# Image embedding stage: written-out steps, centred weights, tables stored by GpSimd, whole-image loads

## The edit

The loops of the image stage are written out for all 56 steps. The projection's weights are centred over their 192 outputs, and their first row is replaced by the centred bias, against a constant 1 in the normalised tile; so the result of a step comes without a mean, and VectorE multiplies it by the gain as it takes it and scales it with one operation per row. A step's result lies in PSUM with its neighbour's, four steps deep and not two; the six turned blocks are copied out with one instruction. The first group is loaded as columns 0 to 7 and 8 to 13, by two queues, and its statistics and scales are made in these two parts. Groups 2 and 3 are loaded as eight whole images each once the group two before is normalised, where before they came as 48 column pieces in two parts. The small tables of the text stage are loaded behind group 2. GpSimd, not the sync queue, stores the mixer's tables and the text stage's table. Two read-backs of the mixer's tables move to the text stage.

```diff
-        PIECES = ((0, 8), (8, GRID))
-        W_LOADS = 6
+        N = NGRP * GRID
+        W_LOADS = 5
+        LATE_LOADS = GB + 3
...
+        def piece(eng, g, b, c, lo, hi, arrived):
+            eng.dma_start(xg[g % 2][b:R:GB, c * PATCH:(c + 1) * PATCH, lo * PATCH:hi * PATCH],
+                          xv[g * GB + b][:, c, :, lo * PATCH:hi * PATCH]).then_inc(arrived, 16)
...
-                                 xv[g * GB + b].rearrange("h c p w -> h c (p w)")).then_inc(x_in[g % 2][0], 16)
-
-            for n in range(2):
-                rows = slice(n * PATCH // 2, (n + 1) * PATCH // 2)
-                for b in BORDER:
-                    sp.dma_start(xg[0][b:R:GB, :, :].rearrange("r (c p) w -> r c p w", c=CH)[:, :, rows, :]
-                                 .rearrange("r c p w -> r c (p w)"),
-                                 xv[b][:, :, rows, :].rearrange("h c p w -> h c (p w)")).then_inc(x_in[0][n], 16)
-            sp.dma_start(vt[:, :, 0:NF], io["L0_txt_var_family_onehot"].rearrange("(p j) f -> p j f", p=128)
-                          ).then_inc(tab, 16)
...
-                sp.dma_start(vint[:, n, :], io["L0_txt_" + name].rearrange("(p j) -> p j", p=128)).then_inc(tab, 16)
+                    sp.dma_start(xg[g % 2][b:R:GB, :, :].rearrange("r (c p) w -> r c (p w)", c=CH),
+                                 xv[g * GB + b].rearrange("h c p w -> h c (p w)")).then_inc(x_in[g % 2], 16)
+
+            for b, c in first_rows()[:BY_SP]:
+                piece(sp, 0, b, c, 0, FIRST, x_in[0])
+            for b, c in first_rows()[:BY_SP]:
+                piece(sp, 0, b, c, FIRST, GRID, x_rest[0])
+            whole(1)
...
-            whole(1)
-            sp.wait_ge(tab, TAB_MADE)
-            sp.dma_start(dr["var_tab"].rearrange("(p j) f -> p (j f)", p=128), vt[:].rearrange("p j f -> p (j f)")
-                          ).then_inc(tab, 16)
-            tables.store(sp)
             for g in range(2, NGRP):
-                for n, (lo, hi) in enumerate(PIECES):
-                    sp.wait_ge(x_normed, GRID * (g - 2) + hi)
-                    for b in BORDER:
-                        for c in range(CH):
-                            sp.dma_start(xg[g % 2][b:R:GB, c * PATCH:(c + 1) * PATCH,
-                                                   lo * PATCH:hi * PATCH],
-                                         xv[g * GB + b][:, c, :, lo * PATCH:hi * PATCH]).then_inc(x_in[g % 2][n], 16)
+                sp.wait_ge(x_normed, GRID * (g - 1))
+                whole(g)
+                if g == 2:
+                    sp.dma_start(vt[:, :, 0:NF], io["L0_txt_var_family_onehot"].rearrange("(p j) f -> p j f", p=128)
+                                  ).then_inc(tab, 16)
+                    for n, name in enumerate(["var_outer_norm", "var_inner_norm", "var_has_outer", "var_has_inner"]):
+                        sp.dma_start(vcol[:, n, :], io["L0_txt_" + name].rearrange("(p j) -> p j", p=128)).then_inc(tab, 16)
+                    for n, name in enumerate(["var_family_id", "var_group_id"]):
+                        sp.dma_start(vint[:, n, :], io["L0_txt_" + name].rearrange("(p j) -> p j", p=128)).then_inc(tab, 16)
...
-            tables.load(pool)
             tables.constants(pool)
             tables.work(pool, x_rstd)
+            tables.store(pool)
...
-            pool.wait_ge(tab, TAB_STORED)
+            pool.wait_ge(tab, TAB_MADE)
+            pool.dma_start(dr["var_tab"].rearrange("(p j) f -> p (j f)", p=128), vt[:].rearrange("p j f -> p (j f)")
+                           ).then_inc(tables.out, 16)
+            pool.wait_ge(tables.out, tables.STORED + 16)
...
+            tables.load(act)
             act.dma_start(wp[:, :, :, :].rearrange("p n c d -> p n (c d)"), wv).then_inc(w_in, 16)
...
+            act.dma_start(bias1[:], io["L0_tok_b_proj"].unsqueeze(0)).then_inc(w_in, 16)
+            act.dma_start(g2[:], io["L0_tok_ln2_g"].partition_broadcast(R)).then_inc(w_in, 16)
+            for b, c in first_rows()[BY_SP:]:
+                piece(act, 0, b, c, 0, FIRST, x_in[0])
+            tables.decays(act)
+            for b, c in first_rows()[BY_SP:]:
+                piece(act, 0, b, c, FIRST, GRID, x_rest[0])
+            for n, name in enumerate(("x_txt", "itok_BS_0_4095")):
...
+            act.dma_start(b2[:], io["L0_tok_ln2_b"].partition_broadcast(R)).then_inc(pos_in, 16)
...
-            tables.functions(act)
...
+            tables.exponentials(act)
...
+
+            def normalise(i):
+                g, w = divmod(i, GRID)
+                part = [n for n, (pg, lo, hi) in enumerate(PARTS1) if pg == g and lo <= w < hi][0]
+                act.wait_ge(x_rstd, part + 1)
+                x = xg[g % 2][:, :, w * PATCH:(w + 1) * PATCH]
+                shift, scale = nb[g % 2][:, w:w + 1], rs[g % 2][:, w:w + 1]
+                act.activation(xc[i % 2][:, 0, 1:PATCH], x[:, 0, 1:PATCH], ACT.Identity, bias=shift, scale=scale)
+                act.activation(xc[i % 2][:, 1:, :], x[:, 1:, :], ACT.Identity, bias=shift, scale=scale
                                ).then_inc(x_normed, 1)
...
-            def take(i, j):
+            def take(i):
                 act.wait_ge(turned, i + 1)
-                act.wait_ge(projected, i + 1)
-                act.copy(xt[j][:, 0:3, :], ps_t[j][0][:])
-                act.copy(xt[j][:, 3:6, :], ps_t[j][1][:]).then_inc(turned_out, 1)
-
-            act.sem_inc(projected, 2)
+                if i >= 2:
+                    act.wait_ge(projected, i - 1)
+                act.copy(xt[i % 2][:, :, :].rearrange("p (a k) r -> p a (k r)", a=2), ps_t[i % 2]).then_inc(turned_out, 1)
...
+            normalise(0)
+            normalise(1)
+            for i in range(N):
+                take(i)
+                if i in ROOT_AT:
+                    root(ROOT_AT.index(i))
+                if i + 2 < N:
+                    normalise(i + 2)
+                g, w = divmod(i, GRID)
+                if g and w == 3:
                     root_y(g - 1)
...
-            def project(i, j):
-                pe.wait_ge(turned_out, i + 3)
-                pe.wait_ge(y_taken, i + 1)
+            def project(i):
+                n = i // 2
+                pe.wait_ge(turned_out, i + 1)
+                if n >= 2 and i % 2 == 0:
+                    pe.wait_ge(y_taken, i - 2)
                 for k in range(KC):
-                    m = pe.matmul(ps_y[j][:], xt[j][:, k, :], wg[:, k, :], start=(k == 0), stop=(k == KC - 1))
+                    m = pe.matmul(ps_y[n % 2][:, i % 2, :], xt[i % 2][:, k, :], wg[:, k, :], start=(k == 0),
+                                  stop=(k == KC - 1))
                 m.then_inc(projected, 1)
...
+            pe.matmul(ps_w, keep["ones"][0:1, :], wg[0:1, 0, :], start=True, stop=True).then_inc(w_sum, 1)
+            turn(0)
+            turn(1)
+            pe.wait_ge(w_ready, 2)
+            for i in range(N):
+                project(i)
+                if i + 2 < N:
+                    turn(i + 2)
...
+            def y_take(n):
+                dve.wait_ge(projected, 2 * n + 2)
+                for j in range(2):
+                    g, w = divmod(2 * n + j, GRID)
+                    dve.tensor_tensor(yg[g % NY][:, w, 0:D], ps_y[n % 2][:, j, :], g2[:], ALU.mult)
+                    dve.bn_stats(sty[:, w, :], ps_y[n % 2][:, j, :]).then_inc(y_taken, 1)
...
-            def y_take(g, w, j):
-                i = g * GRID + w
-                dve.wait_ge(projected, i + 3)
-                dve.tensor_tensor(y_col(g, w), ps_y[j][:], bias1[:], ALU.add).then_inc(y_taken, 1)
-
-            def y_stat(g, w):
-                dve.wait_ge(y_taken, g * GRID + w + 3)
-                hold(dve, tick)
-                dve.bn_stats(col(sty, w), y_col(g, w))
-
-
-            def scale_mul(g, w, n):
-                for a in range(n):
-                    r = y_col(g, w + a)
-                    dve.scalar_tensor_tensor(out=r, in0=r, scalar=muy[:, bass.ds(w + a, 1)], in1=g2[:],
-                                             op0=ALU.subtract, op1=ALU.mult).then_inc(y_mid, 1)
-
-            def scale_add(g, w, n):
-                for a in range(n):
-                    dve.wait_ge(y_mid, g * GRID + w + a + 1)
-                    r = y_col(g, w + a)
-                    dve.scalar_tensor_tensor(out=r, in0=r, scalar=rsy[:, bass.ds(w + a, 1)], in1=col(pos, w + a),
+            def scale_rows(g, lo, hi):
+                for w in range(lo, hi):
+                    r = yg[g % NY][:, w, 0:D]
+                    dve.scalar_tensor_tensor(out=r, in0=r, scalar=rsy[:, w:w + 1], in1=pos[:, w, :],
                                              op0=ALU.mult, op1=ALU.add).then_inc(y_scaled, 1)
-
-            def scale_stats(g, w, n):
-                dve.wait_ge(y_scaled, g * GRID + w + n)
-                hold(dve, tick)
-                for a in range(n):
-                    dve.bn_stats(yg[g % NY][:, bass.ds(w + a, 1), D:HR].rearrange("r a d -> r (a d)"),
```

(237 more changed lines are left out.)

139 lines of the change are left out of this document (49 added, 90 removed).

## The program it belongs to

```python
def _L0_tok_ref(img, ln1_g, ln1_b, W_proj, b_proj, ln2_g, ln2_b, pos_embedding, cls_token):
    x = img.reshape(B, C, h, P, w, P)          # P = 16, h = w = 14
    x = jnp.transpose(x, (0, 2, 4, 3, 5, 1)).reshape(B, h * w, P * P * C)   # 768 features
    x = _layernorm(x, ln1_g, ln1_b)            # (x-mu)*rsqrt(var+EPS)*g+b
    x = jnp.einsum('bnp,pd->bnd', x, W_proj) + b_proj
    x = _layernorm(x, ln2_g, ln2_b)
    cls = jnp.broadcast_to(cls_token, (B, 1, cls_token.shape[-1]))
    x = jnp.concatenate([cls, x], axis=1)
    return x + pos_embedding
```

## Baseline

| quantity | value |
|---|---|
| time before, median of 3 runs | 1270.73 us (1270.67 to 1270.78) |
| profiled execution, its own time | 1267.55 us |
| its span | 1265.8 us |
| busy of the span: TensorE matmul / VectorE / ScalarE / GpSimd | 84% / 60% / 53% / 30% |
| mean granted TensorE clock of the span | 0.927 |
| 0 to 20 us: DMA share, GB/s | 0.86, 190 |
| 40 to 60 us: TensorE and VectorE busy, granted clock | 9.33 us, 0.08 us, 0.67 |
| 120 to 140 us: TensorE and VectorE busy, granted clock | 19.45 us, 18.52 us, 0.87 |
| 160 to 180 us: TensorE and VectorE busy, granted clock | 17.64 us, 19.22 us, 1.00 |
| 220 to 240 us: TensorE and VectorE busy, granted clock | 3.51 us, 16.62 us, 0.67 |

### Its profile

How to read it: one execution, slowest core, us unless ns; L and a number is a source line. 1 busy time by engine, 2 the same in 40 slices (tenths; PEclk the granted TensorE clock), 3 DMA queues, 4 the chain that set the end, 5 groups by cost and what they waited for, 6 DMA issues and landing times. The chain is left out here.

```text
span 1265.8 us, 35316 instructions
## 1 busy us (share of the span) xinstructions
PE 1058.9 (84%) x12843; PEld 1001.9 (79%) x12843; DVE 756.9 (60%) x2335; ACT 673.2 (53%) x1531; POOL 385.5 (30%) x388
## 2 busy tenths in 40 slices
PE   1398988157559999999997599993899999999998
PEld 0388988034449889898995599993899999999998
DVE  3276986866482655647456377775455555555554
ACT  3255664047382424243343266653677777777775
POOL 6777400330001211203122035555133223233232
PEclk9688999578599999999998699996899999999999
DMA  8865521231401334244344789972111111111110
GB/s 201 192 92 132 133 63 49 75 159 48 160 1 32 87 80 129 69 131 106 94 114 121 229 273 295 310 237 84 46 48 49 53 47 48 50 52 50 51 51 18
DMA packets 161294, 134.74 MB, mean 106 GB/s; under 512 B 77556, under 2 KB 150250, under 8 KB 160078
## 3 DMA queue, kind: packets, MB, share of 16 engines
q1 hardware_dynamic: 147166, 112.32, 33.0%
q0 software_dynamic: 10384, 17.49, 4.4%
q10 hardware_dynamic: 3600, 3.01, 0.9%
HBM read 90.07 MB, written 43.53 MB: 106 GB/s over the span
## 5 line engine op out<-in xcount | busy, mean ns | idle before, releaser
L2329 PE MATMUL ph<-zt,wc 64*128 64x128 f32 x3204 | 197.9, 273 | 1.8 <-ACT ht L2230 1.3
L2321 PE MATMUL py<-w2c,ht 64*128 64x192 f32 x2136 | 195.8, 327 | 1.0 <-DVE yb L2271 1.0
L2329 PEld LDWEIGHTS ph<-zt,wc 64*128 64x128 f32 x3204 | 194.8, 189 | 2.1 <-ACT zt L2224 2.1
L2209 POOL DMA_INDIRECT out_dram<-ob,xr x89 | 109.6, 1232 | 271.5 <-DVE ob L2275 267.5
L2230 ACT ACTIVATE ht<-ph,wc 128x128 f32<-128x128 f32 x534 | 158.0, 381 | 50.8 <-PE ph L2329 50.8
L2321 PEld LDWEIGHTS py<-w2c,ht 64*128 64x128 f32 x2136 | 174.8, 188 | 1.3 <-issue 1.3
L348 PE MATMUL ps_y<-wg,xt 128*112 128x192 f32 x672 | 126.6, 341 | 28.7 <-DVE yg L438 28.7
L348 PEld LDWEIGHTS ps_y<-wg,xt 128*112 128x112 f32 x672 | 113.3, 186 | 30.7 <-DVE yg L438 26.4
L1445 POOL TENSOR_TENSOR bd<-rr,mc 128x656 f32<-128x656 f32 x48 | 61.6, 1283 | 235.6 <-PE pb L1602 135.5
L2240 ACT COPY w2c<-w2e 128x1152 f32 x89 | 102.6, 1153 | 44.0 <-PE py L2321 43.7
L2269 DVE TENSOR_TENSOR yb<-py,b2e 128x192 f32<-128x192 f32 x89 | 31.9, 358 | 155.4 <-PE py L2321 155.4
(11 more groups left out here) (331 smaller groups left out, 1899.3 us busy)
## 6 DMA issues: line engine op xcount, KB each, us to landing
y<-yd SPq DMA_DIRECT2D x41, 384.0 KB, 4.9
gp<-kd SPq DMA_DIRECT2D x48, 246.0 KB, 2.8
xr<-xs SPq DMA_DIRECT2D x89, 98.0 KB, 1.9
yd<-yt SPq DMA_DIRECT2D x24, 336.0 KB, 3.1
hb<-h SPq DMA_DIRECT2D x41, 192.0 KB, 5.5
yd<-yt SPq DMA_DIRECT2D x20, 384.0 KB, 3.4
xg<-in_x SPq DMA_DIRECT2D x48, 112.0 KB
xg<-in_x SPq DMA_DIRECT2D x16, 294.0 KB
```

What stands on the lines that cost most here:

```text
L2209: pool.indirect_dma_start(out, bass.IndirectOffsetOnAxis(ap=xr[i % XB][:, ROW - 1:ROW].bitcast(I32), axis=0), ob[i % NB][:], None, bounds_ ...
L2321: m = pe.matmul(py[h][:], ht[i % NB][r, k, :], w2c[i % 2][r, k, :], start=(k == 0), stop=(k == FC - 1))
L2329: return pe.matmul(ph[c % 4][:, c // 4, :], wc[i % NB][r, f:f + 128], zt[i % NB][r, part, :], start=start, stop=stop, skip_group_check=True)
```

## A guess before measuring

The image stage, a TensorE-VectorE pipeline of 56 steps, was taken to hold the program until 238.6 us; it would end near 199 us. Sum: 1270.7 - 39.6 saved + 5 for read-backs and waits = 1236 us, range 1222 to 1250.

## On the chip

Run time went up by 1.6%.

The kernel takes 1289.47 us after the change (1288.86 to 1290.8) against 1270.7 us before. The ratio over the single executions is 1.0158, 95% interval 1.0135 to 1.0181 (the two medians alone would give 1.0148): slower by 19 us, where 1236 us was forecast.

A forecast was written before the change was run, and what follows sets the result against it.

The forecast's parts named there:

- The 24.6 us in which VectorE stood for the second group would be saved: Image stage, group 0: VectorE's 24.6 us stand for the second group's load, issued only at 36.1 us, would be removed.
- The first turn at about 39 us: Start of the image stage: TensorE turns its first column at about 39 us, where before it was 40.75 us.
- 2.65 us a step from there on: Image stage's 56 steps after the first turn: 2.65 us each, projections ending near 187 us, 36 us earlier.
- TensorE can run four steps ahead: Image-stage pipeline: TensorE can run four steps ahead, part of how the change removes the stop for the second group.
- The multiply pass of 20.0 us is off VectorE: Image stage: the change takes the multiply pass's 20.0 us off VectorE, while the input's statistics stay at 545 ns each.
- The whole-image loads are hidden: Image stage: whole-image loads go 24 us early enough to be hidden by a group's 37 us.
- Last rows and stores 12 us instead of 15.8: End of the image stage, after the projections: last rows and their stores take about 12 us, before 15.8 us.
- Some waits for group 3, 2 us: Image stage: some waits for group 3 cost perhaps another 2 us.
- The read-backs cost the text stage 3 us: Text stage: the two read-backs of mixer tables, now placed there, cost it perhaps 3 us.
- GpSimd's stores would hold the stage: Rival: GpSimd's stores behind image loads and gathers hold the image stage until 245 us, total 1277 us; slower overall 0.04.

## Review

### Why the prediction was wrong

**The main cause of the slowdown is new stops of TensorE in the image stage, made by the order of VectorE's work and by GpSimd beside it.** TensorE stood 48.7 us after its first column, before the change 28.7 us. One part is a hold: GpSimd's 9.0 us product and its sums were released by the first part of group 0's scales, and VectorE's small operations for the second part fell beside them and took 3.1, 5.6 and 2.7 us in place of 0.2. With GpSimd's product put later and nothing else, the kernel took 1277.8 us, ratio to the kernel before 1.0062. The other part is a clump: the statistics of the next group, 13 us, stand in two or three places in the last pairs of a group (a pair is two of its 14 steps), and TensorE ran dry behind them (14.9 and 12.8 us). With the statistics spread and nothing else it took 1279.0 us, ratio 1.0078. With both edits it took 1264.3 us, ratio 0.9963 (0.9949 to 0.9977), against 1.0158 for the changed kernel: together they are the whole loss. They are not the whole miss of 53 us: 1264.3 us is still 28 us above the forecast of 1236, with 27.5 us of TensorE's stops left that no run removed.

Point by point:

- *The 24.6 us in which VectorE stood for the second group would be saved.* The wait went, but the time did not stay saved: a new stop of TensorE of 9.4 us came in group 0. Before the change GpSimd's product and sums ran from 39.8 to 59.3 us, behind all scales of group 0 and while VectorE stood (40.1 to 64.7 us). The change split these scales into two parts and left GpSimd's wait at the first, so the second part fell beside the product. The removed wait was not what had kept the two apart: with GpSimd put behind both parts, and the wait still gone, no operation of VectorE was held beside the product.
- *The first turn at about 39 us.* It came at 36.7 us.
- *2.65 us a step from there on.* This is the step that failed: about 148 us for the 56 steps. They took 206.7 us, 3.69 each, and this one term is 58 us too small. Of the 206.7 us, 48.7 are stops. The forecast averaged VectorE's work over a group (with the multiply pass gone it fits), and an average says nothing of when a result is due. VectorE was idle 3.9 us of each pair of steps from 63 to 77 us, and ahead of group 2 had 18 us on end to do (131.95 to 150.1 us), while TensorE had few steps in hand. The places of the statistics stood in the diff and could be read: the 14 columns of group 2, 13.0 us of VectorE, stand in two places, pairs 11 and 12, in which TensorE needs 5.06 us a pair.
- *TensorE can run four steps ahead.* True of the projections' buffers: it never waited for one. But the normalised columns of the next group hang on its scales, which are finished in the last pair but one, and there the buffers do not help. Nor do they help where ScalarE's program puts the wait for a later part's scales ahead of a column that does not need them, as at the stop of 9.4 us.
- *The multiply pass of 20.0 us is off VectorE.* True, and VectorE's busy time from 40 to 240 us fell from 141.1 to 121.4 us. It did not show in the time, for VectorE then waited longer for TensorE: 74.1 us in 20 waits. What the pass is worth without the stops was not tried.
- *The whole-image loads are hidden.* Right. With column pieces put back the kernel took 1290.3 us, as with whole images.
- *Last rows and stores 12 us instead of 15.8.* Right, 12.6 us.
- *Some waits for group 3, 2 us.* There were none: VectorE never waited for its images. The stop of 12.8 us ahead of group 3 is a wait for its scales.
- *The read-backs cost the text stage 3 us.* Of the right size: everything behind the image stage grew by 4.4 us in the traces, 1.7 us of it up to the mixer's first product.
- *GpSimd's stores would hold the stage.* They did not; GpSimd had finished its gathers and then stood 52.6 us until the text stage began.

The rest of the growth (206.7 less the 182.1 us before is 24.6, of which stops are 20.0) was not tried alone and goes with the restarts: behind each of the five stops the first six turns took 1.38 us, against 0.74 us in a running pipeline, and in the window of the longest stop the granted clock was 0.57.

The hold is also what the Trainium skill states in "SBUF — State Buffer", section "SBUF: two separate sides": one port pair for VectorE and GpSimd, locked for a whole instruction. Read beside GpSimd's two long products, that would have warned of an edit which puts operations on SBUF alone, such as the scales, beside them. The trace agrees, with the 3.1, 5.6 and 2.7 us that became 0.17 to 0.18 us when the product moved.

### What to carry to other kernels

For each result that another engine waits for, add up the work that stands ahead of it in the same engine's program and compare it with the steps in hand; an engine at 60% can still be the one that is late. When a piece of work is split into parts, look at every wait that counts them: GpSimd's wait for a count of 1 meant all scales of group 0 before the split and only the first part after it, and the line did not change. When a result is made earlier, look at where the next engine asks for it: with ScalarE's wait moved forward by as many steps as VectorE's work, the stop moved and stayed (10.45 us became 7.46 us two steps sooner, and the kernel's time stayed the same), because columns that did not need the result stood behind the wait.

### What the runs showed of the hardware

An operation of VectorE that is held by GpSimd shows in the trace as a long operation, not as idle time: a `TENSOR_SCALAR` on 112x6 values lasted 3.10 us, the same one 0.17 us with GpSimd quiet. So VectorE's 14.97 us busy between 40 and 60 us hid a wait of some 11 us (3.10, 5.58 and 2.71 us less 0.17 to 0.18 us each), and with GpSimd moved the same window shows 6.25 us, although VectorE gets through more operations in it, 28 against 20. Not every operation is held: beside GpSimd's product and sums, reductions kept 0.17 to 0.18 us, and takes from PSUM 0.34 to 0.36 us. A copy of one row of 192 values at the start of the kernel lasted from 18.05 to 25.80 us and ended 0.1 us after GpSimd's first product (16.72 to 25.69 us). That one stood ahead of the first statistics; what it cost was not tried alone.
